# First expert stage: the gathered blocks' down products as three bf16 passes

**Trace summary.** The page is one execution under the profiler, slowest core; times in us unless marked ns, Lnnn a source line. Parts: engine busy times, 40 slices in busy tenths (PEclk is TensorE's granted clock), DMA queues, the critical chain, the costliest instruction groups (busy, mean ns, idle before and its releaser), DMA issues. The chain is left out here.

```text
span 419.3 us, 9294 instructions; the slowest of 8 cores (413.8 to 419.3 us)
## 1 busy us (share of the span) xinstructions
PE 381.0 (91%) x3535; PEld 302.2 (72%) x3535; DVE 268.6 (64%) x626; ACT 231.6 (55%) x583; POOL 164.5 (39%) x133
## 2 busy tenths in 40 slices
PE   0748999899999999999999999999899998999995
PEld 0635688568998889867665656569867967889994
DVE  3578875663764653146779999959568476954413
ACT  1565565526555456233689686755255554866740
POOL 4000450236588787243129121330014414576451
PEclk9986999899999999999999999999999999999998
DMA  7930999995888883011403000000079920287011
GB/s 172 234 96 3 311 318 330 331 331 204 302 268 297 323 281 117 19 31 40 149 0 78 1 2 0 2 0 2 0 176 318 344 96 0 70 268 273 27 40 54
DMA packets 14863, 61.89 MB, mean 148 GB/s; under 512 B 4059, under 2 KB 8348, under 8 KB 10596
## 3 DMA queue, kind: packets, MB, share of 16 engines
q1 hardware_dynamic: 11764, 45.23, 34.1%
q0 software_dynamic: 2784, 15.92, 11.3%
q10 hardware_dynamic: 272, 0.16, 0.1%
HBM read 58.95 MB, written 2.29 MB: 146 GB/s over the span
## 5 line engine op out<-in xcount | busy, mean ns | idle before, releaser
L973 POOL TENSOR_TENSOR ex_f<-ex_f 128x768 bf16<-128x768 f32 (+3 forms) x57 | 95.9, 1707 | 52.2 <-DMA ex_f<-ex_w_dram 20.8
L1528 PE MATMUL PS<-ex_f,ex_hid 128*124 128x192 f32 x300 | 57.7, 336 | 0.0
L1528 PEld LDWEIGHTS PS<-ex_f,ex_hid 128*124 128x124 f32 x300 | 47.7, 186 | 3.6 <-issue 1.0
L1755 DVE TENSOR_TENSOR ex_hid<-ex_sg,PS 128x372 f32<-128x372 f32 x32 | 17.3, 540 | 43.4 <-ACT ex_sg L1624 43.2
L1624 ACT ACTIVATE ex_sg<-PS 128x372 f32<-128x372 f32 x38 | 18.3, 481 | 39.2 <-PE PS L1476 39.2
L1464 PE MATMUL PS<-ex_xg,ex_f 128*128 128x124 bf16 x228 | 39.6, 217 | 0.0
L1465 PE MATMUL PS<-ex_xg,ex_f 128*128 128x124 bf16 x228 | 39.6, 219 | 0.0
L1466 PE MATMUL PS<-ex_xg,ex_f 128*128 128x124 bf16 x228 | 39.4, 215 | 0.0
L62 PE MATMUL PS<-ident 128*128 128x256 bf16 x203 | 27.4, 281 | 3.7 <-PEq L541 1.7
L552 POOL MEMSET at_qT<- 64x372 f32 x2 | 0.8, 403 | 67.3 <-issue 67.3
L1607 ACT ACTIVATE ex_xg<-PS 64x124 bf16<-64x124 f32 x100 | 26.6, 266 | 0.9
(11 more groups left out here) (391 smaller groups left out, 973.5 us busy)
## 6 DMA issues: line engine op xcount, KB each, us to landing
ex_f<-ex_w_dram SPq DMA_DIRECT2D x10, 1728.0 KB, 14.5
ex_f<-ex_w_dram SPq DMA_DIRECT2D x8, 1155.0 KB, 22.1
mm_wr<-mm_wr_dram SPq DMA_DIRECT2D x1, 2304.0 KB, 39.7
mm_wr<-emb_dram SPq DMA_DIRECT2D x6, 352.0 KB, 13.2
mm_wi<-mm_wi_dram SPq DMA_DIRECT2D x2, 1024.0 KB, 43.8
ex_returned<-ex_y SPq DMA_DIRECT2D x21, 93.0 KB
mm_wo<-mm_wo_dram SPq DMA_DIRECT2D x1, 1728.0 KB, 43.8
mm_wg<-mm_wg_dram SPq DMA_DIRECT2D x2, 768.0 KB, 32.1
```

Source lines behind the costliest of these rows:

```text
L973: return e.tensor_tensor(self.rest_of(w, cols), self.f[:, w % self.slots, cols], self.high(w, cols), ALU.subtract)
L1528: ins = pe.matmul(to, hid[:, r, part, t], weight(c), start=begin, stop=end)
L1755: v.tensor_tensor(hid[:, n % NB, 0, 0:wide], sg[:, n % 2, 0:wide], k.PS[:, b, 0:wide], ALU.mult).then_inc(h_ready, 1)
```

**Old kernel.**

| what | value |
|---|---|
| median time | 423.97 us |
| the profiled execution's own time / its span | 421.71 / 419.3 us |
| TensorE (PE) busy over the span | 381.0 us (91%) |
| GpSimd (POOL) busy over the span | 164.5 us (39%) |
| PE, POOL, DVE busy in 120 to 140 us | 18.70, 15.94, 12.24 us of 20 |
| PE, POOL, DVE busy in 140 to 160 us | 19.53, 15.91, 10.27 us of 20 |
| indirect DMA issue on GpSimd, line 953, in 92 to 180 us | 5, mean 996 ns |
| selection matrices, line 1192, first 6 / last 5 | mean 1376 / 2415 ns |
| TensorE idle for them (line 1436), 92 to 180 us | 1.8 us in 3 waits |
| high-part copy on ScalarE, line 1628 (last dense set) | 481 ns |
| low-part subtraction on VectorE, line 1762 (last dense set) | 545 ns |

**Computes.**

```python
def _swiglu_all(x, gw, uw, dw):      # x [T,192]; gw, uw [E,768,192]; dw [E,192,768]
    g = jnp.einsum('th,eih->tei', x, gw)
    u = jnp.einsum('th,eih->tei', x, uw)
    h = jax.nn.silu(g) * u
    return jnp.einsum('tei,ehi->teh', h, dw)
...
routed_all = _swiglu_all(x, routed_gate, routed_up, routed_down)
routed_out = jnp.einsum('teh,te->th', routed_all, combine)
shared_all = _swiglu_all(x, shared_gate, shared_up, shared_down)
out = (shared_out + routed_out).reshape(B, S, H)
```

**Change tried.**

`halved` becomes true for all sets of the first expert stage but set 0, so their down products are three bf16 passes, hidden and weights each split into a high and a low part. GpSimd makes the low part of the down weights too (1152 columns more per set). LOW_AHEAD goes from 2 to 3: one more set is made during attention, and in the stage GpSimd may be three sets ahead. The hidden rows pass VectorE (product, into PSUM), ScalarE (high part) and VectorE (low part), and the selection matrix is made behind the low part. The second expert stage keeps its products.

```diff
--- before.py
+++ after.py
@@ -894,7 +894,16 @@
 
     def halved(self, w):
 
-        return self.gated and self.dense(w) and w > 0
+        return self.gated and w > 0
+
+    def nth_halved(self, n):
+
+        w, _ = self.steps[n]
+        return sum(1 for x, _ in self.steps[0:n] if self.halved(x)) if self.halved(w) else None
+
+    def halved_sets(self, w):
+
+        return sum(1 for x in range(w + 1) if self.halved(x))
 
     def ready_block(self, n):
 
@@ -1333,6 +1342,7 @@
         h_ready = k.sem(ctx, tag + "h_ready")
         hf_ready = k.sem(ctx, tag + "hf_ready")
         hi_ready = k.sem(ctx, tag + "hi_ready")
+        lo_ready = k.sem(ctx, tag + "lo_ready")
         down_mm = k.sem(ctx, tag + "down_mm")
         h_added = k.sem(ctx, tag + "h_added")
         tile_mm = k.sem(ctx, tag + "tile_mm")
@@ -1353,6 +1363,9 @@
 
         def halves(n):
 
+            if not gated:
+                words = hid[:, n % NB, :, :].rearrange("p a n -> p (a n)").bitcast(BF16)
+                return words[:, 1::2], words[:, 0::2]
             both = hid[:, n % NB, 0, :].bitcast(BF16)
             return both[:, 0:GT], both[:, GT:2 * GT]
 
@@ -1411,7 +1424,7 @@
                     po.tensor_tensor(k.H[:, :], k.H[:, :], src[:, :], ALU.add).then_inc(added, 1)
                 for w in range(low_from, plan.n_sets):
                     choose(w + AHEAD)
-                    after(po, h_ready, plan.starts(w - 2) if w >= 3 else 0)
+                    after(po, h_ready, plan.starts(w - (3 if gated else 2)) if w >= (4 if gated else 3) else 0)
                     eb.low(po, w)
                 po.wait_ge(router.slot_ready, 1)
                 for i in range(2):
@@ -1482,8 +1495,11 @@
                     pe.wait_ge(h_ready, n + 1)
                     r = n % NB
 
-                    if plan.halved(w) and s == 0:
-                        pe.wait_ge(eb.down_low, 1)
+                    if plan.halved(w):
+                        if s == 0:
+                            pe.wait_ge(eb.down_low, plan.halved_sets(w))
+                        if not gated:
+                            pe.wait_ge(lo_ready, plan.nth_halved(n) + 1)
 
                     def weight(c):
                         at = slice(eb.down_at + c * D, eb.down_at + (c + 1) * D)
@@ -1525,7 +1541,15 @@
                             t = slice(i * CAP, (i + 1) * CAP)
                             begin = s == 0 and part == 0 and i == 0
                             end = s == plan.per_block - 1 and part == NP - 1 and i == 2
-                            ins = pe.matmul(to, hid[:, r, part, t], weight(c), start=begin, stop=end)
+                            if not plan.halved(w):
+                                ins = pe.matmul(to, hid[:, r, part, t], weight(c), start=begin, stop=end)
+                                continue
+                            hi, lo = halves(n)
+                            t = slice((3 * part + i) * CAP, (3 * part + i + 1) * CAP)
+                            at = slice(eb.down_at + c * D, eb.down_at + (c + 1) * D)
+                            pe.matmul(to, hi[:, t], eb.high(w, at), start=begin, stop=False)
+                            pe.matmul(to, hi[:, t], eb.rest_of(w, at), start=False, stop=False)
+                            ins = pe.matmul(to, lo[:, t], eb.high(w, at), start=False, stop=end)
                     ins.then_inc(down_mm, 1)
 
                 def turn_hots(i):
@@ -1623,7 +1647,7 @@
                         after(act, h_ready, n - 1)
                         act.activation(sg[:, n % 2, 0:wide], k.PS[:, a, 0:wide], ACT.Silu).then_inc(act_ready, 1)
                         if plan.halved(w):
-                            act.wait_ge(hf_ready, s + 1)
+                            act.wait_ge(hf_ready, plan.nth_halved(n) + 1)
                             after(act, down_mm, n - NB + 1)
                             act.activation(halves(n)[0], k.PS[:, b, 0:wide], ACT.Copy).then_inc(hi_ready, 1)
                     else:
@@ -1753,13 +1777,17 @@
                         else:
                             after(v, down_mm, n - NB + 1)
                             v.tensor_tensor(hid[:, n % NB, 0, 0:wide], sg[:, n % 2, 0:wide], k.PS[:, b, 0:wide], ALU.mult).then_inc(h_ready, 1)
+                    if plan.halved(w) and gated:
+                        v.wait_ge(hi_ready, plan.nth_halved(n) + 1)
+                        hi, lo = halves(n)
+                        v.tensor_tensor(lo, k.PS[:, b, 0:wide], hi, ALU.subtract).then_inc(h_ready, 1)
+                    elif plan.halved(w):
+                        v.wait_ge(h_ready, n + 1)
+                        hi, lo = halves(n)
+                        v.tensor_tensor(lo, hid[:, n % NB, :, :].rearrange("p a n -> p (a n)"), hi, ALU.subtract).then_inc(lo_ready, 1)
                     if w > 0 and s == 0:
                         hots(w + 1)
                     routing(w, s)
-                    if plan.halved(w):
-                        v.wait_ge(hi_ready, s + 1)
-                        hi, lo = halves(n)
-                        v.tensor_tensor(lo, k.PS[:, b, 0:wide], hi, ALU.subtract).then_inc(h_ready, 1)
                     if n == plan.per_dense + 1:
                         for j in range(TPG):
                             add(0, j)
@@ -2514,7 +2542,7 @@
                 po.memset(k.kbd[:, :, :, :, :], 0.0)
 
 
-LOW_AHEAD = 2
+LOW_AHEAD = 3
 LOW_AHEAD_2 = 4
 
 
```

**After the run.** The kernel now needs 6.3% more time.

The changed kernel took 450.86 us (median of four runs, 447.96 to 472.74) against 423.36 us before (422.63 to 425.25). The ratio is 1.0626 with a 95% interval of 1.0566 to 1.0685: slower by some 27 us. The forecast was 427.6 us, between 420 and 434 us.

A forecast was written before the change was run, and what follows sets the result against it. TensorE was taken to bound the kernel (busy 19.5 of 20 us), GpSimd close behind. From 423.97 us, 6.8 us saved on TensorE and 10.4 us added by selection matrices gave 427.6 us, between 420 and 434 us.

The forecast's parts named there:

- TensorE saves 6.8 us: Gathered down products on TensorE: three bf16 passes 0.82 us against 1.08 us for f32, over 26 steps 6.8 us less.
- GpSimd's low parts grow to 6.25 us a set, nearly without a gap: GpSimd in the gathered sets: low parts from 4.18 to 6.25 us, 7.3 us with DMA issue in five overflow sets.
- the set made early as a help: GpSimd: the set made earlier, during attention, buys back one set of the overflow sets' excess over TensorE's own set.
- I charge five of the eleven matrices with the full 2.07 us: +10.4 us: Selection matrices on VectorE sit out GpSimd's run, 2.07 us longer after the change; five of eleven pay: +10.4 us.
- the path of the hidden rows makes the matrix start late: VectorE: the matrix starts over 1 us later, behind the hidden rows' high and low parts (481 and 545 ns).
- The strongest way to the faster side: VectorE gets in between GpSimd's three instructions; only GpSimd's last sets, 2.6 us late, cost: 419.8 us; chance of faster 0.27.

**Why the prediction was wrong.**

The forecast was 427.6 us, between 420 and 434 us. That the kernel would be slower came true; the loss is some 27 us where less than 4 us were forecast.

The main cause of the loss: VectorE's operations with both inputs in SBUF did not run beside GpSimd's low-part subtractions, which also read SBUF. They got in between two subtractions or waited for the end of GpSimd's whole run, however short they are themselves: a matrix then ended 0.41 us behind the run, a small routing operation 0.05 us behind it. The change lengthened GpSimd's runs and once let two follow without a gap. TensorE stood still for the selection matrices, without which it cannot gather the tokens of a set, and for the products queued behind routing operations, and its clock fell after the longer stops. With the matrices and the small routing operations of the gathered sets reading one input from PSUM, and everything else as changed, the kernel took 422.85 us instead of 450.86 us, the same as before the change. The Trainium skill, page "SBUF — State Buffer", section "Who interferes with whom", says that a VectorE instruction with two SBUF inputs contends with a GpSimd instruction that reads SBUF, and it calls the port pair that they share an exclusive lock. The runs agree: a matrix with one input in PSUM took 0.53 us beside a busy GpSimd, one with both inputs in SBUF up to 8.16 us in the changed kernel.

**The step that TensorE saves 6.8 us was right in the term, not in the time.** Three passes took 0.82 us where the f32 product took 1.08 us, as forecast, and an undisturbed step fell from 2.76 to 2.50 us. But with the passes alone, without the new GpSimd work and the longer hidden path, the kernel took 425.21 us, 2 us more than before. GpSimd could still run three sets ahead in it, and one matrix of 7.35 us, behind GpSimd's two sets without a gap, stopped TensorE for 5.1 us. Whether the saving appears without the third set of look-ahead was not tried.

**The step that GpSimd's low parts grow to 6.25 us a set, nearly without a gap, was right in size and wrong in the rest.** A set took 6.24 us. But gaps of 7.0 and 7.5 us stood in the middle of the stage, where GpSimd waited for the held-up TensorE; with the VectorE operations freed it was busy for 19.7 of 20 us (in 132 to 152 and in 152 to 172 us). And the forecast counted the set made early as a help. The permission to be three sets ahead let GpSimd run two sets back to back, 12.42 us. With the look-ahead in the stage put back to two sets, and nothing else changed, the kernel took 441.33 us, some 9 us less.

**The failed step: "I charge five of the eleven matrices with the full 2.07 us: +10.4 us".** The forecast had seen that a selection matrix on VectorE sits out GpSimd's run, and this mechanism was the right one. The term was sized by the growth of one run, and it had to hold four things:
- A matrix can wait for a whole double run: 8.16 us in the changed kernel, and 11.47 us in the kernel with GpSimd's new work alone. TensorE's idle time ahead of the gathers rose from 1.8 to 15.3 us, 13.5 us more. With the matrices alone freed of one SBUF input the kernel took 432.91 us, 17 to 18 us less.
- The later start of the matrix was named and given no price. On the profiled core the eleven matrices together took 24.5 us against 20.3 us before, only 4.2 us more, while TensorE's idle time for them grew by 13.5 us. Before the change TensorE waited 2.5 to 2.7 us less than a long matrix took (0.47 us for one of 3.15 us); after it, only 1.1 to 1.7 us less (2.56 us for one of 3.72 us). So about 1 to 1.5 us of slack were gone at each.
- The small routing operations were not in the sum at all. One of 30 elements per partition took 6.95 us instead of 0.19 us; the products behind it kept TensorE idle for 6.23 us. With the routing operations freed as well as the matrices, the time was 422.85 us, another 10 us less.
- The clock was not in the sum. Before the change it was 1.00 through the whole stage. After it, it was 0.78, 0.70, 0.91 and 0.83 in the four stretches of 20 us from 112 to 192 us. TensorE's busy time there times what the clock lacks, 13.91 x 0.22 + 14.76 x 0.30 + 15.69 x 0.09 + 13.63 x 0.17 = 11.2 us, is an estimate of what that cost, and an upper one, as the clock is partly low while TensorE is idle. Matmuls of 124 columns started 0.10 us apart behind the stop of 6.51 us (177.97, 178.08, 178.18) and 0.055 us apart in an undisturbed step: the lower and the upper of the two levels, 1.2 and 2.4 GHz. The Trainium skill, page "TensorE: Matmul & The Clock Gate", section "Part 1: The HAM clock gate", gives an idle array the lower of them and a busy one the upper; this trace agrees.

An estimate from these figures closes the sum: 13.5 us more idle time for the matrices, 8.5 us for the hidden rows and at most 11.2 us of clock, less 6.8 us that the passes save, are 26.4 us. The last dense set started 26.2 us later.

**The step that the path of the hidden rows makes the matrix start late was right.** The kernel with this path and the passes, but without the new GpSimd work, took 433.41 us, and without the path 425.21 us: 8.2 us. They come mostly from worse meetings with GpSimd's runs (a matrix of 5.07 us, a routing operation of 4.90 us), for with the path in place and the operations freed of one SBUF input nothing is lost against before. A small part is the late start itself: even matrices of 0.53 us still made TensorE wait 2.5 us in 3 waits.

**The strongest way to the faster side was 419.8 us, if VectorE gets in between GpSimd's three instructions.** It did so in part of the meetings (GpSimd's run then grew from 6.24 to 6.54 or 6.62 us) and did not in the costly ones. The kernel with all these operations freed of one SBUF input comes closest to that case, and it took 422.85 us: GpSimd's run ended at 179.44 us, and the last dense set started at 177.47 us, directly behind the low parts of its up weights. GpSimd's lateness was foreseen; the 3.6 + 2.5 us that TensorE still waits for VectorE were not. Two of these waits, 0.95 and 1.11 us, stand behind small operations with a single input in SBUF that took 2.06 and 1.15 us instead of 0.17. How the remaining 3 us divide was not tried.

The costs do not add: GpSimd's new work alone gave +22 us, the passes with the longer path alone +10 us, all together +27 us.

**What to carry to other kernels.**

Before GpSimd is given more elementwise work, list the VectorE operations on the critical path that read both inputs from SBUF: each may last until the end of GpSimd's run, so look for the longest run without a gap, not only at GpSimd's busy share: with the operations freed GpSimd was busier than in the changed kernel (82.7 against 74.3 us of the 100 us from 92 to 192 us), and the loss was gone. Moving one of the two operands to PSUM freed such operations here; a permission to run further ahead makes the runs longer and can cost by itself. An operation with a single input in SBUF can be held too, so check each one's time beside GpSimd's run. And a stop of TensorE of several microseconds is paid twice, in idle time and in the clock behind it.

**What the runs showed of the hardware.**

- VectorE does not surely get in between two GpSimd instructions in a row. The matrix of 8.16 us, started at 168.79 us, had three ends of instructions of GpSimd's run before it (about 170.3, 173.1 and 174.5 us, from the durations of 2.75, 1.4 and 2.07 us) and got in only behind the last, at 176.54 us. Where it did get in, GpSimd's run grew from 6.24 to 6.54 or 6.62 us.
- A blocked operation can start before the GpSimd subtraction does. The routing operation of 6.95 us started at 125.78 us, 0.67 us ahead of GpSimd's run, during the issue of an indirect DMA on GpSimd (125.28 to 126.42 us). Its like took 0.19 us, so it should have ended ahead of the run; it ended behind it. The same order of events stands in two further kernels (6.95 and 4.90 us). So something held it before the run began. That this was the DMA issue is not shown: an operation of the same shape, also with both inputs in SBUF, had started 0.22 us earlier within the same issue and took 0.19 us.
- A blocked operation also costs those that could run: products with an input in PSUM took 0.53 to 0.55 us each, but stood behind it in VectorE's order.
- An operation with a single input, in SBUF, can be held as well: a TENSOR_SCALAR of 5 elements per partition took 2.06 us beside GpSimd's run and 0.17 us without it, and ended 0.02 us behind the run.
